# A fifth depthwise tap on the vector engine in two of three slots of a strip

## The chip, the cores and the metric

One Trainium2 chip, all 8 of its cores. Each core computes one image of the batch of 8, with the same program and no exchange between cores. The metric is the device time in microseconds of the slowest core, as a median of runs. TensorE is called PE in the profile, VectorE DVE, ScalarE ACT, GpSimd POOL, SyncE SP.

## The reference

The input is (8, 224, 224, 96) in float32, channels last. Four layers follow one another, each of this form:

```
y = relu(x)
y = depthwise 3x3 convolution(y), padding SAME, + dw_bias
y = 1x1 convolution(y), 96 to 96 channels, + pw_bias
y = y * inv + (beta - moving_mean * inv),  inv = gamma * rsqrt(moving_var + 0.001)
```

Everything is float32. The nine weights of a depthwise kernel are its taps; tap 3*i + j multiplies the pixel one row above, in or below the output row (i = 0, 1, 2) and one column left, in or right of it (j = 0, 1, 2).

## The kernel before

**Layout.** The image of a core stays in the on-chip tensor img through all four layers, and is overwritten in place. The 224 rows are cut into 4 bands of 56 rows, the 96 channels into 3 groups of 32, and the 12 pairs of group and band are laid out as 3 slots of 4 x 32 partitions. A band is worked through in 7 strips of 8 rows, so a layer has 7 strips, the whole kernel 28, and 28 x 3 = 84 pairs of strip and slot. The strip index t runs over all layers, g is the slot (0, 1, 2). The first strip of a layer (starts_layer) needs rows of neighbouring bands and has extra handling through a tensor halo.

**The depthwise convolution is shared by three engines.** Per strip and slot:

- ACT computes one tap for all 8 rows into a buffer zv (begin_zv, line 403): two instructions of 128x896, one for the even and one for the odd rows of the strip ("parity" 0 and 1). zv has 3 buffers, so begin_zv of one pair of strip and slot waits until the pair three before it has been consumed by PE.
- DVE adds further taps to zv (sum_taps calls add_tap, line 539): one SCALAR_TENSOR_TENSOR of 128x896 for each tap and parity, zv = img x weight + zv. There are three taps per parity (6 instructions) in ordinary strips, and two per parity in first strips of a layer. Each instruction waits for the one before it; the last of each parity signals zv_ready.
- PE does the rest (depthwise, line 329): a weight tile of 32x64 holds two diagonal matrices of taps (diag), so one matmul on one input row window feeds two output rows. PAIR_WINDOWS lists six windows; first strips of a layer use all six, ordinary strips five (the first, the centre column, is left to ACT and DVE). Each window is 2 x 4 matmuls over 448 columns, and each float32 matmul shows as two instructions: 16 instructions per window, 80 per slot in an ordinary strip and 96 in a first strip. Then 16 matmuls (32 instructions, line 338) with an identity matrix add zv to the same PSUM tile.

ACT then copies the PSUM tile to z (copy_z, line 444). The 1x1 convolution (pointwise, lines 357 and 364) takes three outputs per strip from the z of all three slots (96 instructions at line 364, 2 x 48 at line 357), and ACT writes the result back to img with bias and ReLU (write_out, line 458). In layer 0 a ReLU of the input rows of the next strip is also done, slot 0 by DVE (line 522, once per strip, after the taps of slot 0), slots 1 and 2 by ACT (line 399).

**Order.** PE follows a fixed list (phases): in an ordinary strip depthwise of slot 0, then the three pointwise outputs of the strip before, then depthwise of slots 1 and 2. At the end of a layer the last strip's pointwise runs before the first depthwise of the next layer. The two PSUM tiles alternate along this list. DVE works on the pairs of strip and slot in order. ACT is in order too: after copy_z of (t, g) with g > 0 it begins zv of (t+1, g), and zv of (t+2, 0) after the last write_out of strip t. POOL builds the diag tiles of the next layer at the end of a layer (line 272), each as soon as the last strip's depthwise of that slot is done, and scales the pointwise weights once (line 285). SP loads the input (layer 0), moves halo rows, and stores the output (layer 3).

**Tables.** small is one input of 128 partitions that holds the batch norm parameters, the tap weights (TABLE per layer and slot: 12 for the PE pairs, 8 for ACT and DVE) and an identity.

Of the kernel before, what the change touches and what calls it, by code (L numbers as in the profile page):

```python
# [18 lines left out]
ROWS = SUBS * SUB_ROWS  # L19
# [8 lines left out]

PAIR_TAPS = [4, 1, 3, 0, 5, 2, 6, 3, 7, 4, 8, 5]
PAIR_WINDOWS = [(0, 1), (0, 0), (0, 2), (1, 0), (1, 1), (1, 2)]  # L30
ROW_TAPS = [[4, 1, 0, 2], [1, 7, 6, 8]]
ROW_DX = [1, 1, 0, 2]
VECTOR_ROW = [-1, 1]
TABLE = PAIR_TAPS + ROW_TAPS[0] + ROW_TAPS[1]
SINGLE = 1
# [14 lines left out]
def conv_stack(nc, x, small_in, pw_in, out, H, W):  # L50
# [10 lines left out]
    with ctx:  # L61
# [6 lines left out]
        zv = sb("zv", [PARTITIONS, ZV_SLOTS, ROWS, W])  # L68
# [31 lines left out]
        zv_partial = sem("zv_partial")  # L100
        zv_ready = sem("zv_ready")
# [9 lines left out]
        def layer(t):  # L111
            return t // STRIPS

        def starts_layer(t):
            return t % STRIPS == 0
# [9 lines left out]
        def slot_in(l, row):  # L125

            return row + (2 if l % 2 == 0 else 1)
# [24 lines left out]
        def halo_parity(t):  # L152

            if layer(t) == 0 or not starts_layer(t):
                return None
            return 1 if HALO_ROW[layer(t)] == "below" else 0
# [5 lines left out]
        def first_step(t):  # L162

            return 2 if starts_layer(t) else 1

        def pieces_before(q):
            return sum(pieces(i // GROUPS) for i in range(q))
# [135 lines left out]
        def _(pe):  # L303
# [10 lines left out]
            def depthwise(m, t, g):  # L314
                l, n = layer(t), strip(t)
                input_ready(pe, t, g)
                if t == 0 and g == 0:
                    pe.wait_ge(borders_ready, 1)
                if starts_layer(t):
                    pe.wait_ge(diag_ready, GROUPS * l + g + 1)  # L320
                bank_free(m)
                first = 0 if starts_layer(t) else 1
                for k in range(first, len(PAIR_WINDOWS)):
                    down, dx = PAIR_WINDOWS[k]
                    for pair in range(2):
                        row = slot_in(l, ROWS * n + 2 * pair + down)
                        for b in range(BANDS):
                            part = slice(b * GROUP, (b + 1) * GROUP)
                            nc.tensor.matmul(ps[m % 2][pair * 2 * GROUP:(pair + 1) * 2 * GROUP, b, 0:BLK],  # L329
                                             diag[part, g, 2 * k:2 * k + 2, :].rearrange("p k o -> p (k o)"),  # L330
                                             image(part, g, row, SUB_ROWS, SUBS, dx), start=(k == first), stop=False)

                q = GROUPS * t + g
                pe.wait_ge(zv_ready, pieces_before(q + 1))
                for s in range(SUBS):
                    for b in range(BANDS):
                        part = slice(b * GROUP, (b + 1) * GROUP)
                        last = nc.tensor.matmul(ps[m % 2][s * GROUP:(s + 1) * GROUP, b, 0:BLK], ident[part, :],  # L338
                                                zv[part, q % ZV_SLOTS, s:s + SUBS + 1:SUBS, :],
                                                start=False, stop=True)  # L340
                last.then_inc(dw_done, 1)
# [147 lines left out]
        @block.vector  # L489
        def _(dve):  # L490
            done = [0]

            def link(instruction):

                done[0] += 1
                instruction.then_inc(setup, 1)
                dve.wait_ge(setup, done[0])

            dve.wait_ge(small_loaded, 16)
            link(nc.vector.tensor_scalar_add(work[:, 0, :], columns(VAR), BN_EPS))  # L500
            dve.wait_ge(setup_sqrt, 1)
            link(nc.vector.reciprocal(work[:, 2, :], work[:, 1, :]))  # L502
            link(nc.vector.tensor_tensor(work[:, 3, :], work[:, 0, :], work[:, 2, :], ALU.mult))  # L503
            link(nc.vector.tensor_tensor(work[:, 4, :], work[:, 1, :], work[:, 3, :], ALU.add))  # L504
            link(nc.vector.tensor_scalar(work[:, 5, :], work[:, 4, :], 0.5, None, ALU.mult))  # L505
            link(nc.vector.reciprocal(work[:, 6, :], work[:, 5, :]))  # L506
            link(nc.vector.tensor_tensor(scale[:, :], columns(GAMMA), work[:, 6, :], ALU.mult))  # L507
            nc.vector.tensor_tensor(spread[:, :, :], ident.unsqueeze(1).broadcast_to([PARTITIONS, PAIRS, GROUP]),  # L508
                                    scale[:, 0:PAIRS].unsqueeze(2).broadcast_to([PARTITIONS, PAIRS, GROUP]),
                                    ALU.mult).then_inc(spread_ready, 1)  # L510
            link(nc.vector.tensor_tensor(work[:, 2, :], columns(PW_BIAS), columns(MEAN), ALU.subtract))
            link(nc.vector.tensor_tensor(work[:, 3, :], work[:, 2, :], scale[:, :], ALU.mult))
            nc.vector.tensor_tensor(bias[:, :], work[:, 3, PAIRS:WIDE], columns(BETA, PAIRS, PAIRS), ALU.add).then_inc(bias_ready, 1)
            dve.wait_ge(scale_spread, 1)
            nc.vector.tensor_copy(scale_rows, ps[1][:, 0, 0:LAYERS * C]).then_inc(rows_kept, 1)

            def relu_input(n):
                if n >= STRIPS:
                    return
                slot, rows = relu_rows(n)  # L520
                dve.wait_ge(x_loaded[n][0], 16)
                nc.vector.tensor_scalar(flat_rows(0, slot, rows), flat_rows(0, slot, rows), 0.0, None, ALU.max  # L522
                                        ).then_inc(relu_by_vector, 1)

            begun, linked = [0], [0]

            def add_tap(t, g, parity, k, to, source):

                l = layer(t)
                if k > first_step(t):  # L530
                    linked[0] += 1
                    dve.wait_ge(zv_partial, linked[0])
                else:
                    begun[0] += 1
                    dve.wait_ge(zv_begun, begun[0])
                if k == first_step(t) and ends_layer(t) and l > 0 and parity == (0 if l % 2 == 1 else 1):

                    dve.wait_ge(far_copied, 64 * l)
                nc.vector.scalar_tensor_tensor(out=to, in0=source, scalar=tap_weight(l, g, parity, k), in1=to,  # L539
                                               op0=ALU.mult, op1=ALU.add  # L540
                                               ).then_inc(zv_ready if k == 3 else zv_partial, 1)

            def sum_taps(t, g):
                q, l, n = GROUPS * t + g, layer(t), strip(t)
                slot, everything = q % ZV_SLOTS, slice(0, PARTITIONS)
                input_ready(dve, t, g)
                if halo_parity(t) is not None:
                    dve.wait_ge(near_copied, 64 * l)
                    if l > 1:
                        dve.wait_ge(halo_zeroed, 2 * (l - 1))  # L550
                even = slot_in(l, ROWS * n + VECTOR_ROW[0])
                odd = slot_in(l, ROWS * n + 1 + VECTOR_ROW[1])
                for k in range(first_step(t), 4):
                    dx = ROW_DX[k]
                    if halo_parity(t) == 0:
                        add_tap(t, g, 0, k, zv[:, slot, 2:ROWS:2, :], image(everything, g, even + 2, ROWS // 2 - 1, 2, dx))
                        add_tap(t, g, 0, k, zv[:, slot, 0, :], halo[:, g, dx:dx + W])
                    else:
                        add_tap(t, g, 0, k, zv[:, slot, 0:ROWS:2, :], image(everything, g, even, ROWS // 2, 2, dx))
                    if halo_parity(t) == 1:  # L560
                        add_tap(t, g, 1, k, zv[:, slot, 1:ROWS - 2:2, :],
                                image(everything, g, odd, ROWS // 2 - 1, 2, dx))
                        add_tap(t, g, 1, k, zv[:, slot, ROWS - 1, :], halo[:, g, dx:dx + W])
                    else:
                        add_tap(t, g, 1, k, zv[:, slot, 1:ROWS:2, :], image(everything, g, odd, ROWS // 2, 2, dx))

            dve.wait_ge(borders_ready, 1)
            for t in range(TASKS):
                for g in range(GROUPS):
                    sum_taps(t, g)  # L570
                    if g == 0 and layer(t) == 0:
                        relu_input(strip(t) + 1)
# [57 lines left out]
```

## Time and profile before

| what | value |
|---|---|
| runs (us) | 770.39, 766.04, 765.53; median 766.04 |
| profiled execution | 770.96 us, slowest core span 769.1 us |
| spans of the 8 cores | 762.1 to 769.1 us |
| mean granted TensorE clock | 0.842 to 0.848 |
| PE busy | 748.5 us (97%), 14978 instructions |
| DVE busy | 528.2 us (69%), 516 instructions |
| ACT busy | 491.1 us (64%), 362 instructions |
| POOL busy | 31.4 us (4%), 27 instructions |

Spans are from the first to the last instruction of a core. The granted clock is the share of full TensorE speed that the chip allowed; the profile shows it per stretch as PEclk. Instructions of PE overlap, so the mean duration of one matmul is far above the time that one costs: the cost is read from the distance between the starts of groups. DVE instructions overlap a little too.

### The profile page before, as it was taken

The page shows a single profiled execution, that of the slowest core. Times are in us where ns is not written, and L with a number is a line of the kernel's source. Part 1 is how long each engine was busy: PE and PEld are TensorE (multiplying, and loading weights), DVE is VectorE, ACT ScalarE, POOL GpSimd, SP SyncE. Part 2 cuts the span into 40 slices and gives each one's busy share as a digit, 9 for nine tenths or more (in the row PEclk, how much of TensorE's full clock was granted, in tenths as well). Part 3 has the DMA queues.
Part 4 walks back from the last instruction along what each step waited for, and adds up shares of the span by engine and source line. Part 5 has one row for each costly group of instructions (what it writes and reads, how often), then busy time and mean ns, then how long its engine had stood idle before and what let it go on. Part 6 is the DMA issues. An engine that isn't in the chain of part 4 may idle for free.

```text
span 769.1 us, 31326 instructions; the slowest of 8 cores (762.1 to 769.1 us)
## 1 busy us (share of the span) xinstructions
PE 748.5 (97%) x14978; PEld 301.9 (39%) x14978; DVE 528.2 (69%) x516; ACT 491.1 (64%) x362; POOL 31.4 (4%) x27
## 2 busy tenths in 40 slices
PE   2999999999999999999999999999999999999996
PEld 0344434334344443443344334434433443343342
DVE  3998866963499578559079955875609978559630
ACT  4977777774767556665386565666547656565643
POOL 2200000003000000002100000000200000000000
PEclk9988888888898888888899888888889988888887
DMA  8633322300000000000000000000000312330333
GB/s 255 221 110 123 113 83 98 113 2 3 10 10 16 3 3 3 3 3 3 3 17 3 16 3 3 3 3 3 3 3 17 147 56 92 146 128 21 146 146 146
DMA packets 8573, 43.74 MB, mean 57 GB/s; under 512 B 1088, under 2 KB 2944, under 8 KB 8064
## 3 DMA queue, kind: packets, MB, share of 16 engines
q1 hardware_dynamic: 8304, 41.54, 14.9%
q8 instruction: 117, 1.92, 1.0%
q10 hardware_dynamic: 144, 0.21, 0.1%
q14 instruction: 8, 0.07, 0.0%
HBM read 20.85 MB, written 19.35 MB: 52 GB/s over the span
## 4 chain that ended last, share of the span: by engine, by line
PE 97%; DMA 1%; DVE 1%; ACT 0%; issue 0%; DVEq 0%
PE ps L329 52%; PE ps L357 20%; PE ps L338 13%; PE ps L364 12%; DMA small<-small_dram 1%; ACT img L458 0%; PE ps L371 0%; DVE z L505 0%; DVE z L503 0%; DVE z L504 0%; DVE z L508 0%; DVE z L506 0%; DVE z L502 0%; ACT z L389 0%; DVE scale L507 0%
## 5 line engine op out<-in xcount | busy, mean ns | idle before, releaser
L539 DVE SCALAR_TENSOR_TENSOR zv<-img,small,zv 128x896 f32<-128x896 f32 (+1 forms) x480 | 511.8, 1141 | 197.4 <-ACT zv L403 197.4
L329 PE MATMUL ps<-img,diag 32*64 32x448 f32 x6912 | 406.9, 617 | 0.0
L329 PEld LDWEIGHTS ps<-img,diag 32*64 32x64 f32 x6912 | 162.0, 148 | 237.6 <-issue 231.3
L444 ACT ACTIVATE z<-ps 128x1792 f32<-128x1792 f32 x84 | 141.4, 1683 | 174.1 <-PE ps L338 174.1
L458 ACT ACTIVATE img<-ps,bias 128x1792 f32<-128x1792 f32 x84 | 147.7, 1759 | 89.7 <-PE ps L357 57.1
L403 ACT ACTIVATE zv<-img,small 128x896 f32<-128x896 f32 (+1 forms) x168 | 180.1, 1119 | 1.6 <-POOL halo L280 1.4
L357 PE MATMUL ps<-z,pw_bn 32*64 32x448 f32 x2688 | 159.7, 622 | 0.0
L364 PE MATMUL ps<-z,pw_bn 32*32 32x448 f32 x2688 | 103.1, 621 | 0.0
L338 PE MATMUL ps<-zv,small 32*32 32x448 f32 x2688 | 103.1, 619 | 0.0
L357 PEld LDWEIGHTS ps<-z,pw_bn 32*64 32x64 f32 x2688 | 61.6, 148 | 96.4 <-issue 95.9
L364 PEld LDWEIGHTS ps<-z,pw_bn 32*32 32x32 f32 x2688 | 53.2, 107 | 41.8 <-issue 26.1
L338 PEld LDWEIGHTS ps<-zv,small 32*32 32x32 f32 x2688 | 24.6, 107 | 69.9 <-issue 50.4
L272 POOL TENSOR_TENSOR diag<-small 128x384 f32<-128x384 f32 x12 | 23.0, 1921 | 478.8 <-PE ps L338 470.1
L399 ACT ACTIVATE img<-img 128x1800 f32<-128x1800 f32 (+1 forms) x15 | 26.8, 1785 | 0.0
L371 PE MATMUL ps<-z 32*128 32x384 f32 x2 | 1.6, 908 | 14.7 <-DVE z L508 14.7
L539 DVE SCALAR_TENSOR_TENSOR zv<-halo,small,zv 128x224 f32<-128x224 f32 x18 | 8.0, 445 | 0.0
L522 DVE TENSOR_SCALAR img<-img 128x1800 f32<-128x1800 f32 x6 | 7.2, 1192 | 0.0
L500 DVE TENSOR_SCALAR z<-small 128x24 f32<-128x24 f32 x1 | 0.2, 178 | 9.7 <-DMA small<-small_dram 9.7
L371 PEld LDWEIGHTS ps<-z 32*128 32x128 f32 x2 | 0.5, 306 | 14.6 <-issue 14.6
L285 POOL TENSOR_TENSOR pw_bn<-pw_bn,z 128x288 f32<-128x288 f32 x4 | 5.7, 1446 | 5.5 <-DMA pw_bn<-pw_dram 5.5
L403 ACT ACTIVATE zv<-halo,small 128x224 f32<-128x224 f32 x9 | 5.1, 566 | 0.0
L389 ACT ACTIVATE z<-z 128x24 f32<-128x24 f32 x1 | 0.2, 224 | 7.4 <-DVE z L500 7.4
(21 smaller groups left out, 9.5 us busy)
## 6 DMA issues: line engine op xcount, KB each, us to landing
out_dram<-img SPq DMA_DIRECT2D x21, 900.0 KB, 4.3
img<-x_dram SPq DMA_DIRECT2D x18, 900.0 KB, 5.1
img<-x_dram SPq DMA_DIRECT2D x3, 1125.0 KB, 11.8
pw_bn<-pw_dram SPq DMA_DIRECT2D x1, 576.0 KB, 16.6
halo<-img SPq DMA_DIRECT2D x9, 56.0 KB, 2.7
img<-img SPq DMA_DIRECT2D x9, 56.0 KB, 2.0
halo<-img SPq DMA_DIRECT2D x3, 84.0 KB, 2.1
img<-img SPq DMA_DIRECT2D x3, 84.0 KB, 2.7
```

The lines of the kernel that those rows point to most:

```text
L272: nc.gpsimd.tensor_tensor(diag[:, g, :, :], ident.unsqueeze(1).broadcast_to([PARTITIONS, own, GROUP]), small[:, n:n + own].unsqueeze(2).br ...
L285: nc.gpsimd.tensor_tensor(pw_bn[:, l, :, :], pw_bn[:, l, :, :], row, ALU.mult).then_inc(weights_ready, 1)
L329: nc.tensor.matmul(ps[m % 2][pair * 2 * GROUP:(pair + 1) * 2 * GROUP, b, 0:BLK], diag[part, g, 2 * k:2 * k + 2, :].rearrange("p k o -> p ( ...
L338: last = nc.tensor.matmul(ps[m % 2][s * GROUP:(s + 1) * GROUP, b, 0:BLK], ident[part, :], zv[part, q % ZV_SLOTS, s:s + SUBS + 1:SUBS, :], ...
L357: last = nc.tensor.matmul(ps[m % 2][pair * 2 * GROUP:(pair + 1) * 2 * GROUP, s, 0:BLK], pw_bn[part, layer(t), g, 0:2 * GROUP], z_of(t, g, ...
L364: last = nc.tensor.matmul(ps[m % 2][b * GROUP:(b + 1) * GROUP, s, 0:BLK], pw_bn[part, layer(t), g, 2 * GROUP:C], z_of(t, g, b, part), **flags)
L399: nc.scalar.activation(flat_rows(g, slot, rows), flat_rows(g, slot, rows), ACT.Relu).then_inc(relu_by_scalar, 1)
L403: nc.scalar.activation(to, source, ACT.Identity, bias=columns(DW_BIAS, PAIRS + layer(t) * GROUPS + g, 1), scale=tap_weight(layer(t), g, pa ...
L444: nc.scalar.activation(z[:, q % Z_SLOTS, :, :], ps[m % 2][:, :, 0:BLK], ACT.Copy).then_inc(z_ready, 1)
L458: nc.scalar.activation(rows[:, first:first + ROWS, 1:1 + W].rearrange("p (r s) w -> p r s w", s=SUBS), ps[m % 2][:, :, 0:BLK].rearrange("p ...
L522: nc.vector.tensor_scalar(flat_rows(0, slot, rows), flat_rows(0, slot, rows), 0.0, None, ALU.max).then_inc(relu_by_vector, 1)
L539: nc.vector.scalar_tensor_tensor(out=to, in0=source, scalar=tap_weight(l, g, parity, k), in1=to, op0=ALU.mult, op1=ALU.add).then_inc(zv_re ...
```

## The change

In every strip that does not start a layer, slots 1 and 2 give one more window to DVE. PE starts at window 2 instead of window 1 and so leaves out the window (0, 0) with taps 3 and 0; DVE adds tap 3 to the even rows and tap 0 to the odd rows, both reading the even input rows of the strip. Slot 0 is left as it was. That is 24 strips x 2 slots = 48 pairs: each loses 16 PE instructions at line 329 and gains 2 DVE instructions of 128x896. zv_ready is signalled by the fifth tap there. The weight table grows by two taps per layer and slot.

```diff
-ROW_TAPS = [[4, 1, 0, 2], [1, 7, 6, 8]]
-ROW_DX = [1, 1, 0, 2]
+ROW_TAPS = [[4, 1, 0, 2, 3], [1, 7, 6, 8, 0]]
+ROW_DX = [1, 1, 0, 2, 0]
...
+        def extra_tap(t, g):
+
+            return g > 0 and not starts_layer(t)
+
+        def last_step(t, g):
+
+            return 4 if extra_tap(t, g) else 3
...
-                first = 0 if starts_layer(t) else 1
+                first = 0 if starts_layer(t) else 2 if extra_tap(t, g) else 1
...
-                                               ).then_inc(zv_ready if k == 3 else zv_partial, 1)
+                                               ).then_inc(zv_ready if k == last_step(t, g) else zv_partial, 1)
...
-                for k in range(first_step(t), 4):
+                for k in range(first_step(t), last_step(t, g) + 1):
                     dx = ROW_DX[k]
+                    if k == 4:
+                        for parity in range(2):
+                            add_tap(t, g, parity, k, zv[:, slot, parity:ROWS:2, :],
+                                    image(everything, g, slot_in(l, ROWS * n), ROWS // 2, 2, dx))
+                        continue
```

## Rows read from the trace of the kernel before

**Rows 1.** The page: busy time by engine, and the chain that ended last.
```profile
PE 748.5 (97%) x14978; PEld 301.9 (39%) x14978; DVE 528.2 (69%) x516; ACT 491.1 (64%) x362; POOL 31.4 (4%) x27
...
PE 97%; DMA 1%; DVE 1%; ACT 0%; issue 0%; DVEq 0%
```

**Rows 2.** Waits over the span: total us, times, longest.
```profile
DVE zv L539 <- ACT zv L403: 197.4, 26, 22.7
...
PEld ps L338 <- DVE zv L539: 19.5, 23, 0.9
```

**Rows 3.** PE in order of time, a strip of layer 1: start, length, line.
```profile
288.75 4.81 PE L329 MATMUL ps<-img,diag 32*64 32x448 f32 x80
...
294.68 4.86 PE L329 MATMUL ps<-img,diag 32*64 32x448 f32 x80
...
300.67 4.86 PE L329 MATMUL ps<-img,diag 32*64 32x448 f32 x80
305.46 1.26 PE L338 MATMUL ps<-zv,small 32*32 32x448 f32 x32
306.39 3.78 PE L364 MATMUL ps<-z,pw_bn 32*32 32x448 f32 x96
...
315.67 4.81 PE L329 MATMUL ps<-img,diag 32*64 32x448 f32 x80
```

**Rows 4.** PE at the start of layer 1, granted clock 1.00.
```profile
216.54 4.77 PE L329 MATMUL ps<-img,diag 32*64 32x448 f32 x96
...
222.26 4.02 PE L329 MATMUL ps<-img,diag 32*64 32x448 f32 x80
```

**Rows 5.** DVE in order of time, the same strip of layer 1.
```profile
291.89 19.22 DVE L539 SCALAR_TENSOR_TENSOR zv<-img,small,zv 128x896 f32<-128x896 f32 x18 [7.70 <-ACT zv L403]
318.80 2.21 DVE L539 SCALAR_TENSOR_TENSOR zv<-img,small,zv 128x896 f32<-128x896 f32 x2 [7.70 <-ACT zv L403]
```

**Rows 6.** DVE in the first strips of layer 0.
```profile
16.80 5.42 DVE L539 SCALAR_TENSOR_TENSOR zv<-img,small,zv 128x896 f32<-128x896 f32 x4
...
39.19 1.09 DVE L522 TENSOR_SCALAR img<-img 128x1800 f32<-128x1800 f32 x1
40.19 19.21 DVE L539 SCALAR_TENSOR_TENSOR zv<-img,small,zv 128x896 f32<-128x896 f32 x18
59.32 1.09 DVE L522 TENSOR_SCALAR img<-img 128x1800 f32<-128x1800 f32 x1
```

**Rows 7.** ACT after depthwise of a slot 2: copy, then first taps.
```profile
300.86 1.67 ACT L444 ACTIVATE z<-ps 128x1792 f32<-128x1792 f32 x1 [2.26 <-PE ps L338]
302.42 2.16 ACT L403 ACTIVATE zv<-img,small 128x896 f32<-128x896 f32 x2
```

**Rows 8.** PE in strips 1 and 2 of layer 0.
```profile
48.75 4.86 PE L329 MATMUL ps<-img,diag 32*64 32x448 f32 x80
...
54.71 4.88 PE L329 MATMUL ps<-img,diag 32*64 32x448 f32 x80
...
60.69 4.88 PE L329 MATMUL ps<-img,diag 32*64 32x448 f32 x80
65.50 1.24 PE L338 MATMUL ps<-zv,small 32*32 32x448 f32 x32
```

**Rows 9.** Windows on core 3: busy us (instructions) of PE, PEld, DVE, ACT, POOL, then PEclk.
```profile
180.00:200.00 20.00, 20.00 (x393) 7.57 (x385) 0.00 (x0) 8.40 (x5) 2.19 (x3) 0.81 0.01 2
...
208.00:233.00 25.00, 25.00 (x600) 10.56 (x592) 25.00 (x29) 18.07 (x16) 0.56 (x2) 1.00 0.06 14
236.00:262.00 26.00, 26.00 (x527) 10.58 (x518) 19.43 (x19) 15.77 (x12) 0.00 (x0) 0.81 0.05 12
```

**Rows 10.** DVE at the end of layer 0.
```profile
169.13 10.71 DVE L539 SCALAR_TENSOR_TENSOR zv<-img,small,zv 128x896 f32<-128x896 f32 x10
201.55 1.15 DVE L539 SCALAR_TENSOR_TENSOR zv<-img,small,zv 128x896 f32<-128x896 f32 x1 [21.71 <-ACT zv L403]
```

**Rows 11.** Windows on core 0, layer 3, columns as in Rows 9.
```profile
606.00:628.00 22.00, 22.00 (x528) 9.58 (x520) 20.32 (x20) 16.03 (x13) 0.00 (x0) 1.00 0.31 123
```

**Rows 12.** POOL in order of time.
```profile
174.62 5.90 POOL L272 TENSOR_TENSOR diag<-small 128x384 f32<-128x384 f32 x1 [150.12 <-PE ps L338]
189.57 0.83 POOL L272 TENSOR_TENSOR diag<-small 128x384 f32<-128x384 f32 x1 [9.05 <-PE ps L338]
```

**Rows 13.** The chain in order of time: the load of small.
```profile
0.74 8.93 DMA small<-small_dram
```

**Rows 14.** Groups of instructions, shapes kept apart: count, busy us, mean ns, idle before.
```profile
L539 DVE SCALAR_TENSOR_TENSOR zv<-img,small,zv 128x896 f32<-128x896 f32 x462 | 496.6, 1150 | 171.2 <-ACT zv L403 171.2
```

## The prediction

> **What bounds the kernel now.** I read the busy times and the chain first, then the waits, then one ordinary strip on each engine. PE is busy 97% of the span, and the chain that ended last is 97% PE [rows 1]. Busy PE is a modelled figure, so I looked for waits behind it: the only ones between engines that touch PE in quantity are the 23 short ones for zv, 0.9 us at the longest [rows 2], which are waits of the weight load and show no gap in the matmuls. DVE in turn sits idle for ACT's first taps, 197.4 us in all [rows 2]. So PE sets the pace, and DVE has room. How much room must be read strip by strip, because PE's speed is not constant: the granted clock is 0.81 of the 2.4 GHz level in nearly all strips and 1.00 for some 26 us at each start of a layer [rows 9].
>
> An ordinary strip at 0.81 takes 315.67 - 288.75 = 26.92 us on PE [rows 3]. DVE needs 19.22 us of taps in it and idles 7.70 us [rows 5].
>
> **What is removed: 48 x 16 matmul instructions.** A slot of 80 instructions at line 329 takes 305.46 - 300.67 = 4.79 us until its identity matmuls start [rows 3], so 16 of them are 4.79 / 5 = 0.96 us. That the cost really follows the count is shown at clock 1.00: 96 instructions last 4.77 us and 80 last 4.02 us [rows 4], 0.75 us for 16; at 0.81 this would be 0.92. I take 0.96 (the same clock as the strips concerned). All 48 slots are on the chain: the first changed slot of each layer lies behind the fast stretch. The sum is 48 x 0.96 = 46.0 us. An ordinary strip becomes 26.92 - 1.92 = 25.00 us.
>
> **What is added: 96 DVE taps.** Within a run of taps one costs its start-to-start distance: 18 taps from 40.19 to 59.32 [rows 6], 1.063 us each, waits on the tap before included. The new tap has the same form, reads img with the same row step and writes the same zv; I price it the same. A strip then needs 22 x 1.063 = 23.4 us of DVE, and in layer 0 one ReLU more, 40.19 - 39.19 = 1.0 us [rows 6]: 24.4 us. Both are under PE's 25.00 us, by 1.6 and 0.6 us. So DVE stays hidden, but only just: its cover is a PE strip at clock 0.81.
>
> Hidden on average is not yet hidden in each slot. Let P be the moment when PE ends the pointwise of a strip (315.67 in [rows 3]). DVE begins the next slot 0 at P + 3.1 (318.80 [rows 5]), is through it at P + 9.5, through slot 1 at P + 18.0 and slot 2 at P + 26.5. ACT's first taps for slots 1 and 2 follow a depthwise end by the copy and one tap, 302.42 + 1.1 - 300.67 = some 2.9 us [rows 3, 7], that is at P + 7.9 and P + 12.9, ahead of DVE. PE wants slot 0 at P + 10.0 + 4.8 = P + 14.8, slot 1 at P + 25.0 + 3.8 = P + 28.8 and slot 2 at P + 33.9. The margins are 5.3, 10.8 and 7.4 us. In the steady state nothing waits for DVE.
>
> The thin place is the beginning of layer 0, where DVE has no idle time. DVE is at 40.19 when it begins strip 1 slot 1 [rows 6]; with eight taps it ends that slot at 48.7, slot 2 at 57.2, and strip 2 slot 0 at 63.6. PE starts slot 1 at 48.75, then slot 2 at 54.71 - 0.96 = 53.75 and wants its zv at 57.6; strip 2 slot 0 starts at 60.69 - 1.92 = 58.77 and wants zv at 65.50 - 1.92 = 63.58 [rows 8]. Margins are 0.4 and 0.0 us, and grow by 0.6 us per strip afterwards. I charge 0.5 us, between nothing and 2 us if a tap costs 0.1 us more in these 14 to 22 taps.
>
> **What is moved: the idle time of DVE at the ends of layers, and the clock.** DVE idles 21.71 us at the end of layer 0 [rows 10] because it runs 14.3 us ahead of PE (it ends at 179.84, PE starts its last identity matmuls at 194.12). The margin falls to 7.4 us or a little less, so the idle stretch shrinks to about 15 us. Just after this stretch the clock rises to 1.00, with PE at work throughout, and falls again after the first pointwise of the new layer, with DVE at work throughout: DVE 0.00 us busy in 180:200, then 25.00 of 25 at clock 1.00, then clock 0.81 [rows 9]. The same happens at the three starts of layers. What the fast stretch is worth: 4.86 us against 4.02 us for 80 instructions [rows 3, 4], a factor of 1.209, so 26 us x 0.209 = 5.4 us per layer start, 16 us for the three. The PE work around it is unchanged; DVE stops later by some 7 us. I take it that the rise comes somewhat later in the schedule and charge 2.5 us for the three, nearer to nothing than to the whole because DVE is still idle through the whole last pointwise up to its first output, as before. The bounds are a loss of 16 us and a gain: on core 0 in layer 3 a second strip ran at 1.00 [rows 11], which for 22 us x 0.209 = 4.6 us and three layers would be 14 us.
>
> The Trainium skill ("TensorE: Matmul & The Clock Gate", Part 1: The HAM clock gate) says that a peak-current limiter takes a whole die to 13/16 of the clock once three of its cores run dense matmuls, and holds it while the load lasts. The 0.81 of the ordinary strips agrees with it; the rise with PE fully busy, and core 0 at 1.00 while core 3 is at 0.81, do not. By the rule taken as it stands there would be no fast stretch after the change, which is the second case below.
>
> **Small things.** The load of small, 8.93 us at the head of the chain [rows 13], grows by 24 of 416 columns: nothing to 0.5 us, taken as 0. POOL's first diag tile takes 5.90 us while DVE is busy against 0.83 us when it is idle [rows 12], ending just after DVE does; with DVE busy for longer it will end later, at some 185, and PE wants it near 202: nothing. No DMA is added. PE's waits keep their places; ACT waits for no DVE instruction.
>
> **Sum.** 766.04 - 46.0 + 0.5 + 2.5 = 723.0 us. Against the profiled execution the same sum gives 770.96 - 43.0 = 728.0 us, its slowest span 769.1 - 43.0 = 726.1 us. It stood 4.9 us above the median of the runs; I forecast for the median.
>
> **Rivals.**
> 1. The fast stretches disappear, as DVE now works nearly without pause and the idle stretch before them is cut. For it: DVE's idle time is what distinguishes the stretch ahead of the rise; against it: about two thirds of that idle time remain. Price 16 us less the 2.5 already charged: 723.0 + 13.5, 737 us.
> 2. DVE becomes the pace. If taps cost their mean duration of 1.150 us [rows 14] instead of their distance, a strip needs 25.3 us, in layer 0 26.3 us: 18 x 0.3 + 6 x 1.3 = 13 us, 736 us. Against it: the distance is 1.06 us in every stretch read but the first four taps.
> 3. Slower than before: DVE and POOL or the extra reads get in each other's way, and taps cost what the first four do, 5.42 / 4 = 1.355 us [rows 6]. A strip is then 29.8 us, 2.9 us over the old 26.92, in 24 strips 70 us: 836 us. It decides from 26.92 / 22 = 1.22 us per tap. Against it: those four taps ran with POOL's work beside them, and POOL is idle in ordinary strips.
> 4. The clock keeps 1.00 into the second strip at the starts of layers: 723.0 - 14, but DVE's 23.4 us exceeds a PE strip at 1.00 (25.00 / 1.209 = 20.7 us), so half of it is lost: some 716 us.
> 5. The change does not do what it says: the removed matmuls ran beside others for nothing. 766 us; [rows 4] speak against it.
>
> **How the numbers follow.** Forecast 0.63, rival 1 0.16, rival 2 0.08, rival 3 0.03, rival 4 0.08, rival 5 0.02. The forecast's own spread is 718 to 729 (the clock term from 0 to 6 us, the DVE start from 0 to 2, the slot price 0.92 or 0.96, the spread of runs). The range of 714 to 741 takes in rivals 1, 2 and 4. A measurement of this kernel tells about 1% from no change. Every case but 3 and 5 is faster by over 1%: 0.95; within 1% 0.02; slower 0.03.
>
> **What the profile after would show.** Line 329 with 6912 - 768 = 6144 instructions; a strip of about 25.0 us on PE with slots of 64 instructions near 3.85 us; DVE with 576 instructions at line 539, idle 1.6 us per strip in layers 1 to 3 and some 0.6 us in layer 0; an idle stretch of some 15 us at the ends of layers; PEclk 1.00 after them for 20 us or more. Gaps in PE before line 338, released by DVE, would show rival 2 or a too small start term; PEclk of 0.81 throughout would show rival 1. Wrong altogether would be a tap distance above 1.14 us (25.00 / 22).

## The result, and the profile after

The changed kernel took 732.39 us (median of 5 runs, 732.27 to 742.03); the kernel before, run again beside it, took 770.39 us (median of 5 runs, 765.53 to 792.59). The ratio is 0.957, with a 95% interval of 0.947 to 0.967. The forecast was 723.0 us within 714 to 741: the direction is right and the time lies in the range, but the gain forecast from the median then known (766.04) was 43 us, against 38.0 us between the two medians and 38.6 us between the spans of the two profiled executions (769.1 and 730.5). The result also lies above the forecast's own spread of 718 to 729 us. Here and in the experiments single executions are 1 to 7% longer because one die is granted a lower mean clock throughout (742.03 us here, with cores at 0.823; 786.73 us for dve_only, with a die at 0.824, on a chip that otherwise grants 0.89 or more), and none of these was traced.

The page of the changed kernel: busy times, the clock in 40 slices, the chain, and two groups. Lines of the file have moved by 8: 329 is now 337, 338 is 346, 357 is 365, 364 is 372, 539 is 547.
```profile
PE 708.9 (97%) x14210; PEld 284.9 (39%) x14210; DVE 629.1 (86%) x612; ACT 490.2 (67%) x362; POOL 51.6 (7%) x27
...
PEclk9998888888898888888889888888888988888887
...
PE 90%; DVE 5%; DMA 3%; issue 1%; SPq 0%; ACT 0%
...
L547 DVE SCALAR_TENSOR_TENSOR zv<-img,small,zv 128x896 f32<-128x896 f32 (+1 forms) x576 | 613.0, 1137 | 65.5 <-ACT zv L411 65.5
L337 PE MATMUL ps<-img,diag 32*64 32x448 f32 x6144 | 366.9, 621 | 0.0
```
PE issues 768 instructions less [rows 1]. DVE's idle time for first taps has gone from 197.4 us [rows 2] to 65.5. On the chain, DVE's share has gone from 1% to 5% and that of the DMA, now the input load, from 1% to 3%.

PE in order of time, one strip of layer 1 (start, length, line), to be held against [rows 3]:
```profile
275.95 3.89 PE L337 MATMUL ps<-img,diag 32*64 32x448 f32 x64
279.77 1.26 PE L346 MATMUL ps<-zv,small 32*32 32x448 f32 x32
280.96 3.94 PE L337 MATMUL ps<-img,diag 32*64 32x448 f32 x64
284.83 1.26 PE L346 MATMUL ps<-zv,small 32*32 32x448 f32 x32
286.02 4.86 PE L337 MATMUL ps<-img,diag 32*64 32x448 f32 x80
...
291.75 3.78 PE L372 MATMUL ps<-z,pw_bn 32*32 32x448 f32 x96
...
301.03 3.89 PE L337 MATMUL ps<-img,diag 32*64 32x448 f32 x64
```
A strip takes 301.03 - 275.95 = 25.08 us. The same strip on DVE:
```profile
279.08 23.46 DVE L547 SCALAR_TENSOR_TENSOR zv<-img,small,zv 128x896 f32<-128x896 f32 x22 [1.62 <-ACT zv L411]
```
22 taps in 23.46 us and 1.62 us idle, where [rows 5] had 18 taps and 7.70 us.

The beginning of layer 0 on PE, with the two waits for DVE that the change brought:
```profile
48.03 3.94 PE L337 MATMUL ps<-img,diag 32*64 32x448 f32 x64
...
57.28 1.22 PE L346 MATMUL ps<-zv,small 32*32 32x448 f32 x32 [0.26 <-DVE zv L547]
...
63.66 1.22 PE L346 MATMUL ps<-zv,small 32*32 32x448 f32 x32 [0.33 <-DVE zv L547]
```
The windows around the start of layer 1 (columns as in [rows 9]), and DVE at the end of layer 0:
```profile
200.00:208.00 8.00, 8.00 (x161) 2.99 (x152) 8.00 (x11) 4.57 (x5) 0.00 (x0) 0.81 0.10 27
209.00:225.00 16.00, 16.00 (x392) 7.14 (x384) 16.00 (x16) 10.53 (x9) 0.56 (x2) 1.00 0.01 3
227.00:252.00 25.00, 25.00 (x504) 10.16 (x496) 25.00 (x25) 16.37 (x13) 0.00 (x0) 0.81 0.05 13
```
```profile
154.72 23.45 DVE L547 SCALAR_TENSOR_TENSOR zv<-img,small,zv 128x896 f32<-128x896 f32 x22
190.86 1.15 DVE L547 SCALAR_TENSOR_TENSOR zv<-img,small,zv 128x896 f32<-128x896 f32 x1 [12.70 <-ACT zv L411]
```
The fast stretch lasts from about 209 to 226, 17 us, instead of some 26 us before; it ends at the same place of the schedule (at the end of the first pointwise of the layer) and begins in the third depthwise of the layer, no longer in the first. The same length shows at all three layer starts. DVE's idle stretch ahead of it is 12.70 us instead of 21.71 [rows 10].

What stays the same in both kernels is the time at 0.81 in between. The windows that lie wholly in it, the three of the kernel before and then the three of the changed kernel (columns as in [rows 9]):
```profile
47.00:207.00 160.00, 160.00 (x3144) 64.85 (x3136) 109.76 (x105) 111.14 (x81) 7.57 (x3) 0.81 0.20 68
235.00:393.00 158.00, 158.00 (x3104) 63.02 (x3096) 100.74 (x97) 95.81 (x71) 6.49 (x3) 0.81 0.02 4
422.00:580.00 158.00, 158.00 (x3104) 62.89 (x3096) 100.87 (x97) 95.86 (x72) 6.50 (x3) 0.81 0.02 4
```
```profile
48.00:208.00 160.00, 159.42 (x3144) 63.73 (x3137) 145.84 (x143) 118.11 (x88) 15.11 (x3) 0.81 0.20 69
226.00:386.00 160.00, 160.00 (x3153) 62.94 (x3144) 137.26 (x135) 105.06 (x79) 12.59 (x3) 0.81 0.02 6
404.00:563.00 159.00, 159.00 (x3136) 62.90 (x3128) 136.46 (x134) 104.56 (x80) 12.59 (x3) 0.81 0.02 6
```
From the fall to the next rise it is 160 to 162 us in all six, while DVE is busy for 101 to 110 us of it before and for 136 to 146 us after. DVE had been back at work for 6 us when the clock rose before (201.55 [rows 10], rise at 207.8) and for 18 us after (190.86, rise at 208.8). So the fast stretch is what a layer has left beyond some 160 us: from one fall to the next it is 186 us before and 177 to 178 us after, which leaves 26 and 17. An estimate from these numbers agrees: six strips shorter by 1.84 us take 11.0 us from a layer, but x us less at 1.00 give 0.209 x back, so the layer is shorter by 11.0 - 0.209 x. If the time at 0.81 stays, this is x itself: x = 11.0 / 1.209 = 9.1 us. The shorter strips thus account for the whole 9 us without DVE's idle time. Why the clock stays down for that long is open, and no run on this chip varied it.

**Where the 38.6 us are.** A strip is shorter by 26.92 - 25.08 = 1.84 us: 24 x 1.84 = 44.2 us. The two waits give back 0.6 us. The fast stretches lost 3 x 9 = 27 us, at 0.209 us each 5.6 us. The first strip of layer 0 was over 0.7 us earlier (48.03 against 48.75 [rows 8]), before any changed slot. -44.2 + 0.6 + 5.6 - 0.7 = -38.7 us.

### The profile page after: what moved, and what is told of

The parts are those of the page before. It is cut to its first block, busy times and chain, and to the rows that moved or that the text cites. A ratio compares the mean times of both kernels' runs of the same rounds, so it can differ in the third digit from the quotient of the medians.

```text
span 730.5 us, 29886 instructions; the slowest of 8 cores (729.2 to 730.5 us)
## 1 busy us (share of the span) xinstructions
PE 708.9 (97%) x14210; PEld 284.9 (39%) x14210; DVE 629.1 (86%) x612; ACT 490.2 (67%) x362; POOL 51.6 (7%) x27
## 4 chain that ended last, share of the span: by engine, by line
PE 90%; DVE 5%; DMA 3%; issue 1%; SPq 0%; ACT 0%
PE ps L337 45%; PE ps L365 21%; PE ps L372 13%; PE ps L346 13%; DVE zv L547 5%; DMA img<-x_dram 3%; ACT img L466 0%; SPq L230 0%; DVE img L530 0%; SPq L231 0%
## 5 line engine op out<-in xcount | busy, mean ns | idle before, releaser
L547 DVE SCALAR_TENSOR_TENSOR zv<-img,small,zv 128x896 f32<-128x896 f32 (+1 forms) x576 | 613.0, 1137 | 65.5 <-ACT zv L411 65.5
L337 PE MATMUL ps<-img,diag 32*64 32x448 f32 x6144 | 366.9, 621 | 0.0
L337 PEld LDWEIGHTS ps<-img,diag 32*64 32x64 f32 x6144 | 145.4, 148 | 213.8 <-issue 208.4
L280 POOL TENSOR_TENSOR diag<-small 128x384 f32<-128x384 f32 x12 | 42.7, 3565 | 424.5 <-PE ps L346 415.7
```

Of the source, the lines that this page charges most:

```text
L280: nc.gpsimd.tensor_tensor(diag[:, g, :, :], ident.unsqueeze(1).broadcast_to([PARTITIONS, own, GROUP]), small[:, n:n + own].unsqueeze(2).br ...
```

## The experiments

The comparisons ran on three chips that did not behave like the first: the kernel before takes 726.9 to 734.4 us there, and its granted clock has a mean of 0.89 to 0.90 on one die and of 0.95 to 0.96 on the other. Each run is compared with the kernels run beside it. Medians in us, with the lowest and highest where they matter:

| chip | before | changed | others |
|---|---|---|---|
| first | 770.39 | 732.39 | |
| A | 734.11 | | pe_only 691.56, dve_only 734.46 (734.31 to 786.73), fill_gap 739.40, all_slots 744.62 |
| B | 734.38 | 698.52 (after_again, 693.32 to 701.53) | slot2_only 716.35 (707.34 to 752.51), late_slot0 709.04, light_end 707.63 (704.16 to 750.03) |
| C | 726.89 | 693.34 (after_third) | relu_on_act 688.20, fill_short 728.25 (726.40 to 764.98), before_again 726.88 |

**The two halves of the change, apart.** pe_only keeps DVE at three taps, so taps 3 and 0 of these slots are left out altogether:
```diff
-            return 4 if extra_tap(t, g) else 3
+            return 3
```


> Leaves out taps 3 and 0 (window 1) in slots 1 and 2 of the 24 ordinary strips; DVE keeps its three taps. My theory: PE's chain is shorter by 48 x 0.96 = 46 us, and DVE, idle as long as before at the ends of layers, leaves the fast stretches at their 26 us each, so the time is 46 us below before (ratio 0.940), some 7 us below the changed kernel, with no gap before the identity matmuls. Rival, the length of the fast stretch follows PE's own schedule: stretches of 17 us as in the changed kernel and a time within 2 us of it (ratio 0.95).

It measured 691.56 us (689.20 to 695.40), 42.6 us under before, ratio 0.942. dve_only keeps PE's window, so the two taps are added twice:
```diff
-                first = 0 if starts_layer(t) else 2 if extra_tap(t, g) else 1
+                first = 0 if starts_layer(t) else 1
```


> DVE adds the fifth tap, and PE keeps its window 1, so taps 3 and 0 of those slots are counted twice. My theory: the added DVE work costs nothing by itself (23.4 us in a strip of 26.9), but it takes part of DVE's idle time before the starts of layers, so the three fast stretches shrink from 26 us to some 17 to 20 us: 4 to 6 us slower than before (ratio 1.006). Rival, DVE plays no part in the clock: stretches of 26 us and the time of before (ratio 1.000).

It measured 734.46 us against 734.11: the added taps by themselves cost nothing while PE keeps its longer strip. My theory of the clock wanted 4 to 6 us and missed.

The halves don't add up, though. pe_only gained 42.6 us on chip A, the whole change 35.9 us on chip B with the same time before, and 33.6 us on C:

> The changed kernel as it is, on the chip of this comparison. If that chip grants the clock of the first measurement (0.84 as a mean, before at some 770 us), 38 us faster than before and no waits to speak of before the identity matmuls. If it grants 0.90 as a mean (before at some 734 us, as in the four runs ahead of this one): a PE strip is 25.00 x 0.81 / 0.90 = 22.5 us, under DVE's 23.4 (24.4 in layer 0), so DVE is the pace, PE waits some 15 to 20 us in all, and the time is 695 to 710 us, above the 691.6 us of the kernel without the taps. Rival: DVE's lead and the clock that recovers while PE waits hide this, 692 us.

> The changed kernel, as the reference of this comparison: 0.951 of before where the mean clock is 0.90, 0.957 or less where it is 0.84.

On B the time came out in the forecast 695 to 710 us (698.52), on C at 0.954 of before (0.951 expected). The forecast 15 to 20 us of waits did not come on the slower die: they are 3.3 us there (core 3 of after_again) and 28.7 us on the faster one (core 4). The reason shows in the spans of the dies. Medians of the cores of each die, in turn for before_again, after_third (both on C) and pe_only (on A):
```profile
die 0 (median of its cores): 723.7 us, clock 0.904
die 1 (median of its cores): 692.4 us, clock 0.951
```
```profile
die 0 (median of its cores): 690.1 us, clock 0.899
die 1 (median of its cores): 679.4 us, clock 0.958
```
```profile
die 0 (median of its cores): 685.9 us, clock 0.899
die 1 (median of its cores): 652.5 us, clock 0.952
```
On the die at 0.95 the full change brings 692.4 - 679.4 = 13.0 us, while leaving the matmuls out without the taps reaches 652.5 us (on A, where this die took 686 to 692 us before). There DVE is the pace. A strip of layer 1 on core 4 of after_third, PE and then DVE:
```profile
260.60 3.90 PE L337 MATMUL ps<-img,diag 32*64 32x448 f32 x64
264.43 1.25 PE L346 MATMUL ps<-zv,small 32*32 32x448 f32 x32
265.61 3.42 PE L337 MATMUL ps<-img,diag 32*64 32x448 f32 x64
269.06 1.05 PE L346 MATMUL ps<-zv,small 32*32 32x448 f32 x32
270.04 4.06 PE L337 MATMUL ps<-img,diag 32*64 32x448 f32 x80
275.43 1.05 PE L346 MATMUL ps<-zv,small 32*32 32x448 f32 x32 [1.34 <-DVE zv L547]
```
```profile
249.79 51.09 DVE L547 SCALAR_TENSOR_TENSOR zv<-img,small,zv 128x896 f32<-128x896 f32 x48
```
DVE runs 48 taps without a pause, 1.063 us each, and PE waits before slot 0's identity matmuls. Who waited for DVE on core 3 (die 0) and then core 4 (die 1) of after_third, in total, times, longest:
```profile
PE ps L346 <- DVE zv L547: 3.8, 10, 0.6
```
```profile
PE ps L346 <- DVE zv L547: 25.8, 26, 1.3
```
The time of the kernel is that of the slower die, so only the 3.8 us count, and the change keeps most of its gain. At an equal clock of 0.899 the slower dies of pe_only and after_third are 690.1 - 685.9 = 4.2 us apart, about these waits. The rest of the 7.0 us between pe_only and after_again goes with the clock: in one execution of after_again a core of the slower die took 689.7 us at 0.901 and another 699.6 us at 0.889.

**The dose.** slot2_only gives the tap to one slot, all_slots to three:
```diff
-            return g > 0 and not starts_layer(t)
+            return g == 2 and not starts_layer(t)      (slot2_only)
+            return not starts_layer(t)                 (all_slots)
```


> The fifth tap in slot 2 alone. PE saves 24 x 0.96 = 23 us at clock 0.81; DVE needs 20 x 1.063 = 21.3 us in a strip, 22.3 in layer 0, and stays under PE's at either mean clock (25.96 us at 0.81, 23.4 at 0.90). At a mean clock of 0.84: 20 us faster than before. At 0.90: 20 us faster than before too, which is more than half of what the full change brings if that is held back by DVE, and exactly half if it is not.

It measured 716.35 us, 18.0 us under before (20 expected), half of the 35.9 us that two slots bring. So at two slots the slower die pays little for DVE: the 3 to 4 us of waits above.

> The changed kernel with the fifth tap in slot 0 too, in all 24 ordinary strips. My theory: PE's strip would be 24.04 us, DVE's is 24 x 1.063 = 25.5 us, 26.5 in layer 0, so DVE becomes the pace and PE waits before its identity matmuls; its lead at the start of a layer covers a few strips. Per layer 6 strips: PE saves 5.8 us against the changed kernel, DVE lacks 9 us and has some 3 us of lead: about the time of the changed kernel, 0 to 6 us slower, more than 10 us of waits before the identity matmuls, and a clock that rises more often as PE pauses would show as PEclk above 0.81 in ordinary strips. Rival, DVE still has room: 24 x 0.96 = 23 us faster than the changed kernel.

It measured 744.62 us, 10.5 us slower than before, and so some 46 us worse than two slots (10.5 + 35.9, on two chips with the same time before), not 0 to 6: I had set the strips against a clock of 0.84. The strip windows of its slowest core and the wait rows:
```profile
259.00:284.00 25.00, 23.62 (x504) 9.73 (x496) 25.00 (x25) 17.14 (x13) 0.00 (x0) 0.88 0.01 3
```
```profile
PE ps L346 <- DVE zv L547: 53.0, 25, 3.4
```
DVE is busy in the whole window at 24 taps x 1.063 = 25.5 us a strip, PE's strips there take 24.06 us (from 259.99) and 26.98 us in turn, the same 25.5 as a mean, and PE waits 53 us. That is the rival of a DVE that sets the pace, reached by one more slot. late_slot0 adds slot 0 in nine strips only:
```diff
-            return g > 0 and not starts_layer(t)
+            return not starts_layer(t) and (g > 0 or layer(t) > 0 and t % STRIPS >= 4)
```


> The changed kernel with the fifth tap also in slot 0 of the last three strips of layers 1 to 3: 9 more slots with 16 PE instructions less. In these strips DVE needs 25.5 us against PE's 24.0 at clock 0.81; its lead of some 5 us and its idle stretch at the end of the layer cover this. At a mean clock of 0.84: 9 x 0.96 = 8.6 us less for PE, less 1 to 3 us of shorter fast stretches: some 6 us faster than the changed kernel. At 0.90 DVE is behind already: up to 9 x 2.1 = 19 us slower than the changed kernel. Rival at 0.84: the waits eat the gain.

709.04 us, 10.5 us slower than the changed kernel beside it (up to 19 expected there), with 23.9 us of PE waits for zv. The other direction, light_end, drops the tap in the last strip of each layer:
```diff
-            return g > 0 and not starts_layer(t)
+            return g > 0 and not starts_layer(t) and not ends_layer(t)
```


> The changed kernel without the fifth tap in the last strip of each layer. PE gains back 8 slots x 0.96 = 7.7 us of work; DVE stops 4.3 us earlier ahead of each layer start. At a mean clock of 0.84: the fast stretches grow from 17 us towards 22 us, worth 1 us each, net 4 to 7 us slower than the changed kernel; the rival, that the length does not follow DVE's idle time, keeps 17 us. At 0.90: DVE has 17 us less to do where it is the pace, so within 3 us of the changed kernel.

707.63 us, 9.1 us slower than the changed kernel, not within 3: on the slower die PE, not DVE, is the pace, and 8 slots of matmuls came back. By the estimate 8 x 0.96 x 0.81 / 0.90 they are worth 6.9 us; the rest goes with the clock (its cores at 0.90 took 696 to 697 us in one execution, those at 0.89 704 to 706).

**Does the clock follow DVE's idle time?** fill_gap and fill_short keep DVE busy at the ends of layers of the kernel before:
```diff
+                if ends_layer(t) and t + 1 < TASKS:
+                    dve.wait_ge(weights_ready, LAYERS)
+                    for i in range(33):      (26 in fill_short)
...
+                        nc.vector.scalar_tensor_tensor(out=scratch[:, :], in0=table[:, 0:2 * W], ...
```


> The kernel before, with 33 further DVE instructions of 128x448 into a scratch tensor after the last taps of layers 0, 1 and 2, some 20 us that fill DVE's idle stretch there; the output is as before. My theory: with DVE busy through the end of the layer the clock does not rise at the starts of layers, or for a short time only: up to 3 x 5.4 = 16 us slower than before (ratio up to 1.021). Rival, DVE's load does not matter to the clock: stretches of 26 us, at most 1 us for a late first tap.

> The kernel before with 26 instead of 33 DVE instructions of 128x448 into the scratch tensor at the ends of layers 0 to 2, 19.4 us at the 0.747 us that each took, short enough not to delay the first taps (the 33 made PE wait 6.0 us in three places, which is all of their 5.3 us). Where the mean clock is 0.84, my theory says that the rise at the starts of layers comes later or not at all, 5 to 16 us slower than before; rival, the clock does not follow DVE: no change. Where the mean is 0.90: within 2 us of before, as the clock there rises and falls in every strip anyway.

> The kernel before, for its trace on the chip of this comparison. If it is of the kind with 0.90 as a mean (some 734 us): the clock goes to and fro between 0.81 and 1.00 within each strip, and the cores of the faster die end some 40 us before the others. If it is of the first kind (some 770 us): 0.81 in ordinary strips and 26 us at 1.00 at the starts of layers.

fill_gap took 739.40 us, 5.3 us more, but its trace has the cause in a plain wait: the instructions took longer than the gap, and the first depthwise of each layer waited for zv.
```profile
173.34 24.65 DVE L583 SCALAR_TENSOR_TENSOR scratch<-pw_bn,small 128x448 f32<-128x448 f32 x33
```
```profile
PE ps L340 <- DVE zv L541: 6.0, 3, 2.6
```
fill_short closes DVE's idle stretch (19.03 us in before_again) to nothing without that wait, and measured 728.25 us against 726.89; its profiled execution took 726.40 us, with the slower die at 0.904 as before.
```profile
173.46 19.75 DVE L583 SCALAR_TENSOR_TENSOR scratch<-pw_bn,small 128x448 f32<-128x448 f32 x26
```
So on these chips DVE's load does not move the clock. The clock itself behaves differently there: in before_again it falls and rises within each strip with PE busy throughout. Rows of one strip of its core 3: the 96 instructions at line 364 take 3.26 us (3.78 at 0.81 [rows 3]), a later 80 at line 329 4.87 us (4.02 at 1.00 [rows 4]), and the 32 of line 338 take 1.26 us in one slot and 1.10 us in the next.
```profile
289.81 3.26 PE L364 MATMUL ps<-z,pw_bn 32*32 32x448 f32 x96
...
303.32 4.87 PE L329 MATMUL ps<-img,diag 32*64 32x448 f32 x80
...
308.12 1.26 PE L338 MATMUL ps<-zv,small 32*32 32x448 f32 x32
...
314.00 1.10 PE L338 MATMUL ps<-zv,small 32*32 32x448 f32 x32
```
The times at 0.81 have one length here too, 15 to 16 us on the slower die (core 3) instead of 160, and it is the same in before_again, after_third, pe_only, dve_only and fill_short, whatever DVE does. Only in fill_gap, all_slots and late_slot0, where single waits of PE for DVE reach 2.6 us or more, do some of other lengths appear (4 to 8 us, and once 19). For the first chip no experiment could try the cause of the shorter fast stretches, as no comparison ran on a chip that behaves like it; there the six equal times at 0.81 speak for the shorter strips.

**A version that beats both, on chip C.** relu_on_act moves the layer 0 ReLU of slot 0 from DVE to ACT:
```diff
                     copy_z(m, t, g)
+                    if t == 0 and g == 0:
+                        relu_input(1, 0)
+                    if layer(t) == 0 and g == 2:
+                        relu_input(strip(t) + 2, 0)
...
-                    if g == 0 and layer(t) == 0:
-                        relu_input(strip(t) + 1)
```


> The changed kernel with the ReLU of slot 0 in layer 0 moved from DVE to ACT (after the copy of slot 2), so DVE needs 23.4 us instead of 24.4 in a strip of layer 0. Where DVE is the pace (mean clock 0.90, layer 0): 7 ReLUs of 1.0 us off it, 3 to 6 us faster than the changed kernel. Where PE is the pace: only the three waits of 1.1 us at the start go, 1 us. Rival: ACT, 67% busy, gets 1.7 us more per strip ahead of its first taps and hands them over later, no change or up to 3 us slower.

688.20 us (686.94 to 690.10) against 693.34 us (692.99 to 694.01) for the changed kernel beside it: 5.1 us faster, ratio 0.993, with no overlap of the two groups of runs, and 0.947 of before. It was not run on the first chip. PE's waits for zv on core 3 fell from 3.8 us to
```profile
PE ps L346 <- DVE zv L551: 0.9, 1, 0.9
```
In layer 0 (window 50 to 150 of core 3) PE was busy 97.01 us with the ReLU on DVE and 99.06 us with it on ACT:
```profile
50.00:150.00 100.00, 97.01 (x2048) 44.12 (x2032) 100.00 (x95) 80.00 (x58) 0.00 (x0) 0.88 0.31 107
```
```profile
50.00:150.00 100.00, 99.06 (x2134) 43.25 (x2120) 100.00 (x95) 90.01 (x66) 0.00 (x0) 0.90 0.33 107
```
The rest came with the clock, 0.90 against 0.88 in that window.

## Why the prediction was right, and what it missed

- *PE is the pace and DVE has room.* Right on the first chip: 25.08 us a strip on PE, 23.46 on DVE, 1.62 idle against 1.6 forecast. In layer 0 DVE had no idle time at all from 40.15 to 178.2 us, where 0.6 us a strip was forecast. On the other chips right only on the slower die.
- *48 slots x 0.96 us = 46.0 us.* Nearly: 44.2 us. The slot's matmuls take 284.83 - 280.96 = 3.87 us, so a slot lost 0.92 us, the lower of the two prices that I had; scaling the time by instruction count counted the start of a slot as if it shrank too. pe_only supports the half by itself, within its spread of 6 us: 42.6 us at a clock of 0.90, where 46 x 0.81 / 0.90 would be 41.4 and 44.2 x 0.81 / 0.90 39.8.
- *A tap costs 1.063 us more on DVE and nothing on PE.* Right on the first chip, but for the waits of the next point: 23.46 us for 22, and dve_only at 734.46 against 734.11. On the slower die of chip C PE waited 3.8 us for them.
- *The thin place at the beginning of layer 0.* Right in place: margins of 0.4 and 0.0 us became waits of 0.26 and 0.33 us in exactly these two slots. That the size agrees too, 0.6 us against 0.5, is in part luck, as PE began this strip 0.7 us sooner than in the kernel before, for a reason that lies ahead of any changed slot.
- *The clock term.* This is the step that failed. I charged 2.5 us, on the ground that the rise would come only somewhat later in the schedule, and expected 20 us or more at 1.00. The rise came almost two depthwise slots later, in all three layers, left 17 us and cost 5.6 us. With the slot price this is the difference between the 43.0 us forecast and the 38.6 us of the spans: 1.8 + 3.1 + 0.1, less the 0.7 us at the start. The cause that I named for the shift, DVE's idle time, is not borne out: three runs that cut it or took it away on other chips (dve_only, fill_gap, fill_short) changed nothing through the clock. What the two traces show in its place is that the clock stays at 0.81 for 160 to 162 us after each fall, in both kernels, so that a layer that becomes shorter loses the difference from its fast stretch. I priced the shorter strips and the fast stretch apart, but the second follows from the first: it gives 3 x 9.1 x 0.209 = 5.7 us.
- *The baseline.* 766.04 us was the median of three runs, and five give 770.39. The profiled execution, 770.96 us, stood nearer to the usual time than that median; taking the sum from it gave 728.0, 4.4 us from the result instead of 9.4.
- *Rivals.* The lost fast stretches (1) came in part, by 9 of 26 us each, and the shorter strips suffice for that without the reason given there. DVE as the pace (2) did not decide here, but it was priced by the wrong cause: I let the taps become dearer, while on other chips PE became faster. I had written that the cover is a PE strip at 0.81, and had not asked what another granted clock does to it. Rival 3 was not seen: no tap distance above 1.07 us in ordinary strips. Rival 4 was not seen on the profiled execution; in two others, untraced, two of the eight cores had a mean of 0.855 and ended some 10 us before the slowest. Rival 5 is refuted by pe_only.
- *The peak-current rule.* The Trainium skill ("TensorE: Matmul & The Clock Gate", Part 1: The HAM clock gate) lets the clock of a die stay at 13/16 for as long as the dense load lasts. The traces here differ: 1.00 at three layer starts on the first chip with PE busy for 25.00 of 25 us [rows 9], and rises within each strip on the slower die of the others.

## What to carry to other kernels

Work moved off the bounding engine is worth its start-to-start time there, but its cover must be checked slot by slot and at the fastest clock that the bounding engine may be granted, not only on average at the clock of one trace: here DVE's 23.4 us hid under a strip of 25.1 us at 0.81 and stuck out by over 1 us on a die at 0.95. A clock that changes with time must be priced together with the work: here a layer whose strips became 11 us shorter lost 9 us of its fast stretch. Balance ends abruptly: one slot brought 18 us, two 36, and with three the kernel was 10.5 us slower than at the start. Once the helper engine is the tight one, look for small work on it that a third engine can take; one ReLU per strip in one layer gave 5 us, 2.9 of them in waits and the rest with the clock.

## What the runs showed of the hardware

The same program ran at 770, 734 and 727 us on different chips, with a mean granted clock of 0.84 on both dies of the first and of 0.89 and 0.90 on the slower die of the others. The clock accounts for the difference: counted with 1.209 for time at 1.00, the traces of 769.1 and 724.4 us hold the same work within 0.5% (an estimate from the mean clocks of 0.842 and 0.904). With PE at work, the clock stayed at 0.81 for 160 to 162 us each time on the first chip and for 15 to 16 us on the slower die of the others. A comparison needs its reference beside it.

DVE's taps hold up POOL. The diag tile of [rows 12] took 5.90 us beside DVE's taps before; in the changed kernel, with DVE busy for longer, it takes 13.45 us and ends 0.7 us after the last tap (178.17), against 0.83 us when DVE is idle.
```profile
165.42 13.45 POOL L280 TENSOR_TENSOR diag<-small 128x384 f32<-128x384 f32 x1 [139.90 <-PE ps L346]
179.45 0.83 POOL L280 TENSOR_TENSOR diag<-small 128x384 f32<-128x384 f32 x1 [0.59 <-PE ps L346]
```
The taps keep their pace beside it (23.45 us for 22 is 1.066 each, the tail of the last included). The Trainium skill ("SBUF — State Buffer", SBUF: two separate sides) says that a DVE instruction with two inputs in SBUF contends with a GpSimd instruction that reads SBUF, and that the loser blocks fully. The trace agrees that it blocks, and here for a whole row of 12 or more taps and not for one. Nothing here waits for that tile, which PE wants at 193.6, but the margin has shrunk.
